# One decoder layer on eight cores: bias rows in one fp32r matmul, context load in two parts, copies moved to VectorE, work reordered

## Chip, cores, metric

One Trainium2 chip (trn2), all 8 cores, one batch element per core, no communication between them. The time is the device time in microseconds (us) of the slowest core for one execution.

## The reference

Per batch element, x is 256 tokens by 256 features, the context is 64 tokens by 256. Three sublayers, each followed by a layer norm of the sum:

```
x = LN(x + Attn(x))       16 heads of 16, 4 key/value heads, RoPE, causal softmax, biases on q, k, v, out
x = LN(x + Cross(x, ctx)) 16 heads; q from x, k and v from ctx; scores clipped to +-50, masked keys at -50;
                          delta = LN(rs * (ctx_out @ Wo.T + bo)) * gamma + beta, rs = clip(residual_scale, 0, 0.3)
x = LN(x + FFN(x))        y = relu(x @ up)^2 @ down + (x @ expert) * (sum of the two largest of x @ gate)
                          then LN(y) * gamma + beta
```

## The kernel before

The 256 tokens are two tiles t = 0, 1 of 128 tokens. Each of the five engines runs one fixed list of instructions in program order, written out by hand at the end of its block; semaphores tie them together. The order of these lists is therefore what decides who waits for whom. SP (SyncE) issues all loads at the start, one after another: `first` (half of x, half of the q/k/v weights, RoPE tables), `second`, `third`, `ctx_pack` (context, Wk, Wv, small columns, mask), `early` (bias rows, x), `proj`, `late`, `wup`, `wdn`.

PE (TensorE) first runs 31 filler matmuls (`keep_warm`, L428). Then it projects q, k, v (`project_qkv`, L455) in two parts of 192 columns per tile, so four groups; a bias matmul is part of each group (`bias_rows`, L446): a stationary 128 x 128 matrix `ones_k` whose row 0 is ones, times `bias_w`, whose row 0 is the bias and the rest zeros, both fp32. ACT (ScalarE) copies each group to `qk` (L857), DVE (VectorE) and POOL (GpSimd) rotate it (L1047, L1056, L319, L1066). To transpose with fp32r matmuls and keep fp32 exactness, q and k are stored as a rounded high part (ACT, `split_hi`, `split_k_hi`) and a remainder (DVE, `split_lo`, `split_k_lo`) side by side in `q_stk`, `k_stk`; PE transposes them against the identity (`turn_k` L486, `turn_q` L496), and ACT copies the results to `kz` and `qT` (`keep_k`, `keep_q`).

Scores are computed twice. `scores_for_max(n)`, n = 0 to 11 (L528, and L532 which adds the causal mask), is queries by keys; DVE takes the row maximum (`row_max`, L1103) into a spare column of `q_stk`. Then PE transposes the queries again with the maximum in them (`turn_q_max`, L496 into `bank_kt`), ACT copies them (`keep_q_max`, L857), and `scores(n)`, n = 0 to 11 (L551), gives keys by queries with the maximum already taken off. ACT exponentiates them (`exps`, L916), POOL masks the eight diagonal tiles (`causal`, L338). `sums` and `values` (L560) give softmax sums and weighted values; DVE takes reciprocals (`inverse_sums`, L1162) and products (`weighted`, L1177); `residual_out` (L589, L591) puts x plus the output bias, as high and low part, into the bank, and `project_out` (L594) adds the projection. Then `stats`, `spread`, POOL's `inverse_root` and `first_norm` give x1; PE transposes it (`turn_x1` L433), ACT copies it (x1T), and `project_xq` (L612) makes the cross queries.

The context keys and values are projected by `project_ctx` (L468, L473) in the opening, into one bank. ACT makes the block-diagonal keys `k_bd` from it (`keep_ctx_keys`, L904), DVE the values `v_bd` (`keep_ctx_values`, L1094). `cross_scores` (L635), `cross_exps` (L928), `clip` on DVE (L1158), `cross_sums` (L647), `cross_values` (L661), `bias_xout` (L589 and L591 with `bo_hi` and `bo_lo`, which are the output bias on all rows), `project_xout` (L594). The feed-forward part has `ffn_up` (L703) in fp32, `relu` and squares, `ffn_down_hi`/`ffn_down_lo` (L716, L730) as three fp32r products, and `expert` (L691), the expert and gate products, also as three fp32r products, which need the remainder `x2T_lo` (`x2_low`, L1205). Fillers (`keep_warm`) stand in the cross attention as well. At the very start DVE also clears all buffers that need zeros or ones.

## Time and profile before

| | us |
|---|---|
| median of 3 runs | 70.02 |
| lowest, highest | 69.81, 75.47 |
| the profiled execution's own time | 70.18 |
| its span, slowest core (core 0) | 68.5 |
| spans of the eight cores | 67.5 to 68.5 |
| PE, DVE, ACT, POOL busy in core 0 | 59.6, 47.8, 34.4, 30.4 |

The span runs from the first to the last instruction of a core; the execution's own time has 1.7 us more around it. All rows below are of core 0. Loads are under way from 1.7 to about 24 us; from then until the result is stored almost nothing is transferred.

### The profile page before, as it was taken

What the parts mean: (1) busy time and instruction counts of PE and PEld (TensorE: products, weight loads), DVE (VectorE), ACT (ScalarE), POOL (GpSimd) and SP (SyncE); (2) the same over time, 40 slices, a digit from 0 to 9 for tenths busy, and PEclk for the clock granted to TensorE, in tenths of its full rate; (3) what the DMA queues carried; (4) which work ended last, traced back from release to release, by engine and by line L of the source; (5) the groups of instructions that cost most, each with busy time, mean ns of one, the idle gap of its engine ahead of it and who ended that gap; (6) DMA issues with size and microseconds to landing.
All of it is one profiled execution on the core that took longest, in us unless ns stands there. A gap on an engine that the chain in (4) does not pass through costs nothing.

```text
span 68.5 us, 1581 instructions; the slowest of 8 cores (67.5 to 68.5 us)
## 1 busy us (share of the span) xinstructions
PE 59.6 (87%) x565; PEld 48.8 (71%) x565; DVE 47.8 (70%) x140; ACT 34.4 (50%) x82; POOL 30.4 (44%) x58
## 2 busy tenths in 40 slices
PE   1999999999998999998998988989999999995000
PEld 1999999798764547545567856969998999993000
DVE  3770667799999047377798677783888729988840
ACT  0600286949589999995170034219359456220010
POOL 5910343000049995969204540397339991033200
PEclk9999999999999999999999999999999999999955
DMA  0779999999995100000000000000000000000012
GB/s 0 205 220 192 267 263 291 316 314 324 334 344 220 43 5 0 0 10 0 0 0 0 14 0 0 0 0 10 0 0 0 0 0 0 0 0 0 0 66 87
DMA packets 1593, 6.04 MB, mean 88 GB/s; under 512 B 177, under 2 KB 690, under 8 KB 1330
## 3 DMA queue, kind: packets, MB, share of 16 engines
q1 hardware_dynamic: 1584, 5.94, 28.7%
q8 instruction: 4, 0.07, 0.4%
q14 instruction: 3, 0.02, 0.1%
q10 hardware_dynamic: 2, 0.00, 0.0%
HBM read 5.68 MB, written 0.26 MB: 87 GB/s over the span
## 4 chain that ended last, share of the span: by engine, by line
PE 57%; ACT 17%; DVE 15%; issue 4%; POOLq 1%; POOL 1%; DVEq 0%
PE bank_warm L428 7%; ACT probs L916 6%; PE tile_a L703 6%; PE tile_b L703 5%; PE tile_b L594 3%; ACT wdn_hi L857 3%; PE tile_a L528 3%; DVE bn L1109 2%; PE bank_s L551 2%; PE tile_a L455 2%; PE tile_b L528 2%; PE bank_s L455 2%; ACT k_bd L904 2%; PE bank_s L647 2%; DVE sx L1158 2%
## 5 line engine op out<-in xcount | busy, mean ns | idle before, releaser
L338 POOL TENSOR_SCALAR_AFFINE_SELECT probs<-probs 128x512 f32<-128x512 f32 x8 | 5.0, 634 | 9.5 <-ACT probs L916 9.4
L428 PE MATMUL bank_warm<-warm 128*128 128x128 bf16 x55 | 5.3, 273 | 1.4 <-DVE warm L1267 1.4
L349 POOL TENSOR_TENSOR wdn_lo<-wdn,wdn_hi 128x256 fp32r<-128x256 f32 x8 | 6.3, 812 | 0.5 <-ACT wdn_hi L857 0.5
L916 ACT ACTIVATE probs<-bank_s 128x512 f32<-128x512 f32 x10 | 5.7, 603 | 1.2 <-PE bank_s L551 1.1
L330 POOL TENSOR_TENSOR rstd_r<-mv_r,neghalf 128x1 f32<-128x1 f32 x4 | 2.2, 550 | 8.4 <-DVE mv_r L1120 8.3
L428 PEld LDWEIGHTS bank_warm<-warm 128*128 128x128 bf16 x55 | 4.6, 126 | 1.6 <-DVE warm L1267 1.4
L1162 DVE RECIPROCAL rec<-tile_b 128x128 f32<-128x128 f32 x4 | 3.7, 940 | 2.8 <-PE tile_b L560 2.8
L373 POOL TENSOR_TENSOR x_beta<-x,late 128x256 f32<-128x256 f32 x4 | 2.9, 731 | 3.4 <-DVE x L1128 3.4
L1103 DVE TENSOR_REDUCE q_stk<-tile_a 128x2 fp32r<-128x512 f32 (+1 forms) x6 | 4.1, 689 | 0.4
L319 POOL TENSOR_TENSOR rot_s<-qk,first 128x96 f32<-128x96 f32 (+1 forms) x4 | 1.9, 466 | 5.6 <-ACT qk L857 5.6
L551 PE MATMUL bank_s<-qT,kz 128*128 128x512 f32 x10 | 4.2, 456 | 0.2 <-ACT probs L916 0.2
L1103 DVE TENSOR_REDUCE q_stk<-tile_b 128x2 fp32r<-128x512 f32 (+1 forms) x6 | 4.1, 688 | 0.0
L703 PE MATMUL tile_a<-x2T,wup 128*128 128x128 f32 x32 | 4.0, 278 | 0.0
L703 PEld LDWEIGHTS tile_a<-x2T,wup 128*128 128x128 f32 x32 | 3.8, 192 | 0.2 <-ACT x2T L857 0.2
L703 PE MATMUL tile_b<-x2T,wup 128*128 128x128 f32 x32 | 3.9, 275 | 0.0
L1109 DVE BATCH_NORM_STATS2 bn<-tile_b 128x6 f32<-128x256 f32 x4 | 1.7, 430 | 2.9 <-PE tile_b L594 2.9
L703 PEld LDWEIGHTS tile_b<-x2T,wup 128*128 128x128 f32 x32 | 3.7, 192 | 0.0
L1047 DVE TENSOR_TENSOR rot_c<-qk,first 128x192 f32<-128x192 f32 (+1 forms) x4 | 1.3, 352 | 2.7 <-ACT qk L857 2.7
L560 PE MATMUL tile_b<-probs,ones_pad 128*32 128x256 f32 x48 | 3.2, 385 | 0.0
L560 PE MATMUL tile_a<-probs,v_pad 128*32 128x256 f32 x48 | 3.2, 381 | 0.0
L349 POOL TENSOR_TENSOR h_lo<-probs,h_hi 128x256 fp32r<-128x256 f32 x4 | 2.8, 736 | 0.0
L528 PE MATMUL tile_a<-kz,qT 128*128 128x256 f32 (+1 forms) x8 | 2.8, 386 | 0.0
(200 smaller groups left out, 183.3 us busy)
## 6 DMA issues: line engine op xcount, KB each, us to landing
wup<-up_dram SPq DMA_DIRECT2D x1, 1024.0 KB, 15.9
wdn<-down_dram SPq DMA_DIRECT2D x1, 1024.0 KB, 18.1
late<-late_dram SPq DMA_DIRECT2D x1, 776.0 KB, 14.6
proj<-proj_dram SPq DMA_DIRECT2D x1, 768.0 KB, 11.4
ctx_pack<-ctx_dram SPq DMA_DIRECT2D x1, 643.5 KB, 7.9
early<-early_dram SPq DMA_DIRECT2D x1, 640.5 KB, 9.8
first<-first_dram SPq DMA_DIRECT2D x1, 352.0 KB, 3.4
out_dram<-out_sb SPq DMA_DIRECT2D x2, 128.0 KB, 2.2
```

The lines of the kernel that those rows point to most:

```text
L338: pool.affine_select(out=tile, in_=tile, compare_op=ALU.is_ge, fill=0.0, base=0, pattern=[[0, R], [1, P]], channel_multiplier=-1)._wait_ge ...
L349: return pool.tensor_tensor(lo, whole, hi.bitcast(F32), ALU.subtract)
L373: pool.tensor_tensor(dst[:, t, :], src[:, t, :], row(beta), ALU.add)._wait_ge(done, t + 1).then_inc(dst_done, 1)
L428: filler = nc.tensor.matmul(bank_warm[:, 0:P], warm[:, :], warm[:, :], start=True, stop=True)
L528: part = nc.tensor.matmul(blocks[:, 2 * i:2 * i + 2, :], qT[:, gp, t, r * P:(r + 1) * P], kz[:, 2 * gp:2 * gp + 2, 0:keys], start=(i == 0) ...
L551: nc.tensor.matmul(out_bank[:, :], kz[:, g, kt * P:(kt + 1) * P], qT[:, g // 2, t, :], start=True, stop=True)._wait_ge(qmT_kept, 2 * t + g ...
L560: last = nc.tensor.matmul(out_bank[PAIR * g:PAIR * (g + 1), 0:C * P].rearrange("p (c q) -> p c q", q=P), weights(kt, g)[:, DH * (1 - odd): ...
L703: last = nc.tensor.matmul(up_units(t, j, j + 1), wup[:, c, j * P:(j + 1) * P], x2T[:, t, c, :], start=(c == 0), stop=(c == C - 1))
L916: nc.scalar.activation(probs[:, g, t + kt, :], exp_banks[n][:, :], ACT.Exp, scale=SCALE)._wait_ge(st_done, n + 1).then_inc(exp_done, 1)
L1103: nc.vector.tensor_reduce(q_stk[:, t, first:first + heads, AT_MAX], max_banks[n][:, :].rearrange("p (r k) -> p r k", k=keys), AX.X, ALU.ma ...
L1109: sums = nc.vector.bn_stats(bn[:, NORMS.index(name), t, 0:6], rows_of(name, t))
L1162: nc.vector.reciprocal(rec[:, t, c, :], tile_b[t][:, c * P:(c + 1) * P])._wait_ge(sum_done, t + 1).then_inc(rec_done, 1)
```

## The change

Bias: the two fp32 operands become fp32r. `ones_r` has ones in row 0 and row 32, `bias_r` has the rounded bias in row 0 and what rounding left in row 32; one full-height matmul adds both. The bias is loaded twice (rows 0 and 32 of `bias_b`), and DVE rounds it and forms the remainder (`bias_parts`). `bias_xout` does likewise with `bo_r`: one matmul instead of two. `bias_rows(1, 1)` moves ahead of `project_qkv(0, 1)`.

Context load: `ctx_pack` is split into `ctx_k` (context once, Wk, columns, mask; 647 columns) and `ctx_v` (context twice, Wv; 768 columns), and `ctx_v` is loaded behind `early`. `project_ctx(False)`, the keys, stays in the opening; `project_ctx(True)`, the values, goes behind `project_out(0, 1)`.

DVE takes over two of ACT's jobs: `keep_ctx_keys`, and the last query copy, `keep_q_max_v(1, 1)`, which stands behind the reciprocals and products of tile 0. Clearing of buffers moves from the start to later places in DVE's list. POOL copies v (`keep_v`) between its rotations and takes `down_low` and `expert_low` earlier. Many steps change places on all engines.

```diff
@@ bias, PE @@
-                bias = nc.tensor.matmul(qkv_banks[t][part][:, 0:PART], ones_k[:, :],
-                                        bias_w[:, part * PART:(part + 1) * PART], start=not closes, stop=closes)
+                bias = nc.tensor.matmul(qkv_banks[t][part][:, 0:PART], ones_r[:, :],
+                                        bias_r[:, part * PART:(part + 1) * PART], start=not closes, stop=closes)
                 if closes:
-                    bias._wait_ge(bias_in, 16)
+                    bias._wait_ge(bias_lo_done, 1)
@@ bias_xout, PE @@
-                    pe.wait_ge(bo_hi_done, 1)
                     pe.wait_ge(bo_lo_done, 1)
-                add_rows(t, bo_hi[:, :], bo_lo[:, :], xexp_done, 4 * t + 2)
+                nc.tensor.matmul(tile_b[t][:, 0:D], ones_r[:, :], bo_r[:, :], start=True,
+                                 stop=False)._wait_ge(xexp_done, 4 * t + 2)
@@ loads, SP @@
-            sp.dma_start(ctx_pack[:, :], ctx_d).then_inc(ctx_in, 16)
+            sp.dma_start(ctx_k[:, :], ctx_k_d).then_inc(ctx_k_in, 16)
             sp.dma_start(early[:, :], early_d).then_inc(early_in, 16)
+            sp.dma_start(ctx_v[:, :], ctx_v_d).then_inc(ctx_v_in, 16)
@@ POOL's list @@
             turned(0, 0)
             turned(0, 1)
+            keep_v(0)
             turned(1, 0)
             turned(1, 1)
+            keep_v(1)
...
@@ ACT's load and list @@
-            act.dma_start(bias_w[0:1, :], b_qkv)._wait_ge(bias_zero, 1).then_inc(bias_in, 16)
+            act.dma_start(bias_b[0:LOW + 1:LOW, :], b_qkv)._wait_ge(bias_zero, 1).then_inc(bias_in, 16)
...
             keep_qkv(1, 0)
+            keep_qkv(1, 1)
+            keep_k(0)
+            keep_q(0, 0)
             split_hi(0, 1)
-            keep_qkv(1, 1)
-            keep_q(0, 0)
+            split_hi(1, 0)
             split_k_hi(1)
-            keep_k(0)
-            split_hi(1, 0)
             split_hi(1, 1)
@@ DVE, new functions @@
+            def bias_parts():
+                nc.vector.tensor_copy(bias_r[:, :], bias_b[:, :])._wait_ge(bias_in, 16).then_inc(bias_hi_done, 1)
+                nc.vector.tensor_tensor(bias_r[LOW:LOW + 1, :], bias_b[LOW:LOW + 1, :],
+                                        bias_r[LOW:LOW + 1, :].bitcast(F32),
+                                        ALU.subtract)._wait_ge(bias_hi_done, 1).then_inc(bias_lo_done, 1)
+            def keep_q_max_v(t, gp):
+                nc.vector.tensor_copy(qT[:, gp, t, :], bank_kt[:, :])._wait_ge(qmT_done, 2 * t + gp + 1).then_inc(qmT_kept, 1)
+            def keep_ctx_keys():
+                dve.wait_ge(small_set, 1)
+                for c in range(C):
+                    for odd in range(2):
+                        last = nc.vector.tensor_scalar(k_bd[:, c, odd * S2:(odd + 1) * S2],
+                                                       bank_ctx_k[:, c * S2:(c + 1) * S2], cols[:, 4 + odd:5 + odd],
+                                                       bk_half[:, odd, c:c + 1], ALU.mult, ALU.add)
@@ DVE's list, middle @@
             weighted(attnT, rec, 0, 0, pv_done, rec_done, attn_done)
             weighted(attnT, rec, 1, 0, pv_done, rec_done, attn_done)
+            keep_q_max_v(1, 1)
+            bias_halves()
+            clip_bounds()
+            scaled_bias()
+            scaled_weights()
             stats("r1", 0)
             spread("r1", 0)
             first_norm(0)
-            scaled_weights()
+            keep_ctx_keys()
             keep_ctx_values()
@@ PE's list, feed-forward @@
             turn_x2(1)
-            ffn_down_hi(0, 0)
+            expert(0)
             ffn_up(1, 0)
             ffn_up(1, 1)
             ffn_up(1, 2)
             ffn_up(1, 3)
+            expert(1)
+            ffn_down_hi(0, 0)
```

PE's list from the row maximum's last matmul on. Before, in the order of the list (L551 is `scores`, L496 `turn_q_max`, L560 `sums` into tile_b and `values` into tile_a, L594 `project_out`):

```order
L551 MATMUL bank_s_1<-qT,kz 128x512
L496 MATMUL bank_kt<-ident_r,q_stk 128x128 x4
L551 MATMUL bank_s_0<-qT,kz 128x512
L551 MATMUL bank_s_1<-qT,kz 128x512
L560 MATMUL tile_b<-probs,ones_pad 32x256 x8
L560 MATMUL tile_a<-probs,v_pad 32x256 x8
L551 MATMUL tile_a<-qT,kz 128x512
L551 MATMUL tile_b<-qT,kz 128x512
L551 MATMUL bank_s_0<-qT,kz 128x512
L551 MATMUL bank_s_1<-qT,kz 128x512
L589 MATMUL tile_b<-xbo_hi,ident_r 128x256
L591 MATMUL tile_b<-xbo_lo,ident_r 128x256
```

The same place in the changed kernel (its L558 is `scores`, L503 `turn_q_max`, L567 `sums` and `values`, L596 and L598 `residual_out`):

```order
L567 MATMUL tile_b<-probs,ones_pad 32x256 x8
L567 MATMUL tile_a<-probs,v_pad 32x256 x8
L558 MATMUL bank_s_0<-qT,kz 128x512
L558 MATMUL bank_s_1<-qT,kz 128x512
L503 MATMUL bank_kt<-ident_r,q_stk 128x128 x4
L558 MATMUL bank_s_0<-qT,kz 128x512
L596 MATMUL tile_b<-xbo_hi,ident_r 128x256
L598 MATMUL tile_b<-xbo_lo,ident_r 128x256
L558 MATMUL bank_s_1<-qT,kz 128x512
L558 MATMUL tile_a<-qT,kz 128x512
L558 MATMUL tile_b<-qT,kz 128x512
```

The sums and values of tile 0 moved from behind score 7 to ahead of score 4.

ACT's list from the first copy with the maximum of tile 1 on, before (L857 with qT is `keep_q_max`, L916 `exps`, L904 `keep_ctx_keys`):

```order
L857 ACTIVATE qT<-bank_kt 128x512
L916 ACTIVATE probs<-bank_s_1 128x512
L916 ACTIVATE probs<-bank_s_0 128x512
L916 ACTIVATE probs<-bank_s_1 128x512
L857 ACTIVATE qT<-bank_kt 128x512
L904 ACTIVATE k_bd<-bank_warm,bk_half,ctx_pack 128x64 x4
L857 ACTIVATE xbo_hi<-x_bo 128x256
L916 ACTIVATE probs<-bank_s_0 128x512
```

And in the changed kernel (L865 copies, L912 `exps`):

```order
L912 ACTIVATE probs<-bank_s_1 128x512
L865 ACTIVATE weg_hi<-late 128x528
L865 ACTIVATE xbo_hi<-x_bo 128x256
L865 ACTIVATE qT<-bank_kt 128x512
L912 ACTIVATE probs<-bank_s_0 128x512
L912 ACTIVATE probs<-bank_s_1 128x512
L912 ACTIVATE probs<-bank_s_0 128x512
```

The context keys and the second copy left ACT's list; the expert weights' rounding and the rounding of x plus bias, which needs POOL's addition, now stand ahead of the first copy.

## Rows read from the trace of the kernel before

**Rows 1.** The page, part 1: busy us, share of the span, instructions.
```profile
PE 59.6 (87%) x565; PEld 48.8 (71%) x565; DVE 47.8 (70%) x140; ACT 34.4 (50%) x82; POOL 30.4 (44%) x58
```
**Rows 2.** Chain of waits, 6 to 14 us: start us, us, what.
```profile
6.25 0.64 PE tile_a L446 x2
6.89 0.62 PE tile_b L446 x2
7.51 0.33 PE bank_s L446 x2
...
11.46 0.89 PE bank_warm L468 x8
12.35 0.92 PE bank_warm L473 x4
13.27 0.45 PE tile_a L528 x2
...
13.95 0.23 PE tile_b L528 x2
```
**Rows 3.** Timeline of ACT: start us, us, engine, line, operation, tiles.
```profile
12.03 0.75 ACT L857 ACTIVATE kz<-bank_kt 64x256 fp32r<-64x256 f32 x2
```
**Rows 4.** Transfers: bias queue in 4 to 5 us; context load, us to landing.
```profile
q10 hardware_dynamic: 2, 0.00, 0.5%
...
ctx_pack<-ctx_dram SPq DMA_DIRECT2D x1, 643.5 KB, 7.9
```
**Rows 5.** Timeline of DVE, the last two row maxima.
```profile
21.15 0.69 DVE L1103 TENSOR_REDUCE q_stk<-tile_a 128x2 fp32r<-128x512 f32 x1
21.76 0.68 DVE L1103 TENSOR_REDUCE q_stk<-tile_b 128x2 fp32r<-128x512 f32 x1
```
**Rows 6.** Chain of waits, 19 to 32 us.
```profile
19.43 0.52 PE bank_s L551 x2
...
21.38 0.61 ACT probs L916
...
23.69 1.28 ACT k_bd L904 x4
...
29.37 2.08 ACT wdn_hi L857 x4
```
**Rows 7.** Timeline of all engines, 22 to 32 us; in brackets idle before, releaser.
```profile
23.20 0.60 ACT L857 ACTIVATE qT<-bank_kt 128x512 fp32r<-128x512 f32 x1
...
23.77 1.07 PE L560 MATMUL tile_b<-probs,ones_pad 128*32 128x256 f32 x16
23.90 1.41 POOL L345 TENSOR_TENSOR x_bo<-early 128x256 f32<-128x256 f32 x2
...
24.91 1.77 DVE L1162 RECIPROCAL rec<-tile_b 128x128 f32<-128x128 f32 x2 [2.47 <-PE tile_b L560]
...
26.60 0.42 DVE L1177 TENSOR_TENSOR attnT<-tile_a,rec 128x128 f32<-128x128 f32 x2
...
26.96 0.28 PE L591 MATMUL tile_b<-xbo_lo,ident_r 128*128 128x256 f32 x1
...
27.08 1.03 PE L594 MATMUL tile_b<-proj,attnT 128*128 128x256 f32 x4
...
31.77 0.49 PE L612 MATMUL tile_b<-x1T,proj 128*128 128x128 f32 x2 [0.27 <-ACT x1T L857]
```
**Rows 8.** Chain of waits, 43 us: the fillers ahead of the second cross sums.
```profile
43.33 0.80 PE bank_warm L428 x14
```
**Rows 9.** Timeline of DVE, last clip, and the first remainder of x2T.
```profile
43.46 0.31 DVE L1158 TENSOR_SCALAR sx<-sx,hi_clip 128x256 f32<-128x256 f32 x1
...
50.98 0.85 DVE L1205 TENSOR_TENSOR x2T_lo<-x2T,x2T_hi 128x256 fp32r<-128x256 f32 x1
```
**Rows 10.** Groups: line, engine, operation, tiles, count, busy us, mean ns.
```profile
L1201 DVE TENSOR_TENSOR h_lo<-probs,h_hi 128x256 fp32r<-128x256 f32 x4 | 1.6, 420 | 1.4 <-ACT h_hi L955 1.4
```
**Rows 11.** Who waited for whom: us in total, times, longest.
```profile
PEld tile_a L703 <- ACT x2T L857: 0.2, 1, 0.2
```

More of the change, by code:

```diff
@@ L772, in _ @@
             scores_for_max(10)
-            scores(3)
             scores_for_max(11)
+            sums(0, 0)
+            values(0, 0)
             scores(4)
@@ L778, in _ @@
             scores(6)
+            residual_out(0)
             scores(7)
-            sums(0, 0)
-            values(0, 0)
             scores(8)
@@ L897, in keep_q @@
                 copy(qT[:, gp, t, :], bank_q[gp][:, :])._wait_ge(qT_done, 2 * t + gp + 1).then_inc(qT_kept, 1)
-            def keep_ctx_keys():
-                act.wait_ge(small_set, 1)
-                for c in range(C):
-                    for odd in range(2):
-                        last = nc.scalar.activation(k_bd[:, c, odd * S2:(odd + 1) * S2],
-                                                    bank_ctx_k[:, c * S2:(c + 1) * S2], ACT.Identity,
-                                                    bias=bk_half[:, odd, c:c + 1], scale=cols[:, 4 + odd:5 + odd])
-                        if c == 0 and odd == 0:
-                            last._wait_ge(ctx_done, 1)
-                last.then_inc(kbd_done, 1)
             def keep_q_max(t, gp):
@@ L1008, in _ @@
             keep_xq_a(0)
+            bo_high()
             cross_exps(0, 0)
```

237 lines of the change are left out of this document (126 added, 111 removed).

## Prediction

> **What bounds the kernel now.** I read the page first. PE is busy 87% of the span [rows 1], so work that leaves PE or waits that end on PE are what can shorten it; but the chain of waits, read next, shows two stretches of different kind. From the start to 21.4 us the chain is PE alone: the four fp32 bias matmuls take 0.64, 0.62 and then 0.33 us each (the step from 0.62 to 0.33 is TensorE going from its 1.2 to its 2.4 GHz level at 7.5 us; the profile's own clock figure does not show it, the durations do), and the context projections take 0.89 (keys) and 0.92 us (values) directly ahead of the first score matmul at 13.27 [rows 2]. From 21.4 to 31.7 us the chain is mostly ACT: it writes the context keys (1.28), runs exponentials, rounds the down weights (2.08) [rows 6], and the timeline shows the copy of the last queries ahead of the keys (from 23.20 to 23.69) and PE waiting 0.27 us for ACT's x1T ahead of L612 at 31.77 [rows 7]. After that the order on all engines is nearly the same before and after, up to 43 us. Last I read the timelines of DVE and POOL: DVE waits 2.5 us ahead of its reciprocals at 24.91 [rows 7], so it has room exactly where ACT has none.
>
> **The change part by part.** I walk the new order with the old durations.
>
> *Bias.* Four fp32 matmuls of 192 columns cost 0.64 + 0.62 + 0.33 + 0.33 = 1.92 us [rows 2] (the fourth takes what the third takes). One fp32r matmul of 256 columns takes 0.12 us from start to start (26.96 to 27.08) [rows 7] at the high level, so twice that at the low one. For 192 columns I take 0.10 high, 0.17 low: about 0.7 us for the four, all still at the low level. Ends: nothing saved (0.33 high, 0.64 low, if fp32r ran as fp32 does) and 1.5 us saved. I take 1.2 us, near the fp32r row. The price is a new wait: PE now waits for DVE, which waits for the bias transfer. Its two packets move between 4 and 5 us [rows 4], by finer windows at 4.2 to 4.4; a cast of 384 columns and a one-row subtraction behind it, about 1.1 us by the DVE rows of 256 columns (0.42 each) [rows 10], end at about 5.6. PE needs them at 6.25. So 0.6 us of cover; if it were gone, the first copy by ACT, and all behind it, would be late by the lack.
>
> *Opening.* With 0.4 us off the first bias and more off the next, the last projection ends at about 9.2 us, a little under 1 us earlier. ACT now copies keys right behind it (0.75 us for the two halves [rows 3]) and the first queries (0.50), so PE can begin scores at about 10.9; PE fills the time with the context keys (0.89). Their load is now about half of 643.5 KB, which took 7.9 us [rows 4]: it lands between 8 and 10.3, where PE wants it at 9.9. Scores thus begin 2.4 us earlier, but this is not kept: DVE has the remaining rotations and one more row maximum ahead of the second key remainder. The twelve row maxima, one per 0.61 us [rows 5], then end at 21.0 to 21.1 instead of 22.44. Gain here 1.4.
>
> *Middle.* The group sums and values of the first token tile (L560) move ahead of scores 4 to 11. They need four masked tiles; exponential 3 comes at about 18.7 now, POOL's mask ends at 20.0, so the sums start at 20.2 instead of 23.77 [rows 7]. The rounding of x plus bias is now ahead of the third query copy on ACT, and waits for POOL's addition (0.7 us each [rows 7]) at about 20.7. ACT stands still for 0.8 us there, but PE is busy with sums and values until 22.1, so this costs nothing; without that cover it would cost its 0.8. The reciprocals (1.77) and two products (0.42) [rows 7] run 21.3 to 23.5 on DVE, and behind them stands the new copy of the last queries, 0.6 to 0.7 us by a row maximum over the same 512 columns [rows 5]. It ends at 24.15. Scores 8 to 11 wait for it: four at 0.26 [rows 6], then the output projection 1.03 [rows 7], end at 26.2 instead of 28.1. **Term 1: -1.9 us.** PE stands still for 0.6 us ahead of score 8. Queued behind the copy on DVE are bias halves, bounds and scaled weights (1.4 us), done at 25.6, before the norm needs DVE.
>
> *After the projection.* The context values (0.92) now stand on PE's path [rows 2]: **term 2: +0.9.** The keys' copy on DVE, about 1.0 us by the 1.28 that ACT takes [rows 6], lies beside PE's sums. ACT has lost four key copies, one query copy and one rounding, 2.1 us, and its weight rounding ends at 28.9, so PE's wait of 0.27 for x1T goes [rows 7]: **term 3: -0.3.** L612 starts at 30.5. Late next is PE itself, in every step up to 33.
>
> *Cross attention.* One bias matmul less per tile, 0.12 each; in the first tile 0.1 of it counts. In the second, eleven fillers stand before it and eight after instead of five and fourteen. The 14 fillers end at 44.13, while the clip that the sums wait for is done at 43.77 [rows 8, 9]; now PE is ready at 43.5 in old time. The reciprocal behind it is then held by DVE, so 0.2 of the 0.3 stays. **Term 4: -0.3.**
>
> *Feed-forward.* The gate products of tile 0 (six fp32r matmuls, 0.73) stand where four of the down products (0.48) stood, while ACT copies x2T. PE's load of the next up weights waited 0.2 us for that copy [rows 11]; the wait is now filled. **Term 5: -0.2.** The matmuls left behind are the same in number.
>
> The Trainium skill's page "SBUF — State Buffer", section "SBUF: two separate sides", speaks against this part: a DVE operation with two SBUF inputs and a GpSimd operation that reads SBUF exclude each other, and the one that starts first holds the ports to its end. The trace agrees: x2T_lo, started while POOL ran, took 0.85 us, and the same form in h_lo took 0.42 [rows 9, 10]. By the rule the first x2 remainder, which the gate products wait for, would come 0.4 late if POOL's addition of beta started first, and term 5 would be +0.2; if DVE starts first it stays -0.2. DVE has it directly behind the norm and POOL must first see the norm's semaphore, so I take the second.
>
> **Sum**: -1.9 + 0.9 - 0.3 - 0.3 - 0.2 = -1.8 us. The profiled execution took 70.18 us (span 68.5), so 68.4 on its own scale; the median of the runs, 70.02, is 0.16 lower, which makes 68.2. Against this each new wait restarts PE. The first pair of score matmuls, behind a wait, took 0.45 where the next pair took 0.23 [rows 2]; for one half of such a restart that I cannot place I give back 0.1. **Forecast 68.3 us**, 2.5% below 70.02, its own range 67.7 to 69.0.
>
> **Rivals.**
> Less is kept (69.2 us): the opening's gain is 0.5 instead of 1.4, because the bias matmuls at 192 columns cost as fp32 (1.2 us back) or the bias transfer or the key load comes late; PE's work then fixes the middle, as all five terms lean on it. For it: no row shows fp32r at 192 columns. Against: fp32r at 128 and 256 columns costs far below fp32.
> More is kept (67.2 us): PE's remaining waits close up: 1.2 us of bias work is gone, and about 1.7 us of waits that the walk leaves in PE's path (ahead of the first scores 0.9, ahead of score 8 0.6, small ones 0.2) could shrink by half. Against it: row maxima, one per 0.61, hold PE whatever it does [rows 5].
> The change does nothing (70.0 us): the chain through ACT is replaced by one of equal length through DVE, with the copies moved there costing what they cost on ACT and the 0.9 of term 2 on top. Against: DVE's idle 2.5 us at 24.91 [rows 7].
> Slower (71.5 us): the last queries' copy stands behind reciprocals that stand behind the sums, which wait for POOL's fourth mask; ACT stands behind POOL's addition in turn. Every us that the sums start later than 20.2 goes to score 8. The gain is used up at 22.1; at 23.7, where the sums start today, it is a loss of 1.5 us. It decides from 22.1 on. For it: three engines in a ring with a wait on each. Against: the fourth exponential must come 1.9 us later than I place it.
>
> **How the numbers follow.** Forecast 0.57, more 0.12, less 0.20, nothing 0.06, slower 0.05. A measurement of this kernel can tell about 2%, 1.4 us, from no change, so faster means below 68.6. That is all of "more" and most of the forecast's case, 0.50 of 0.57: 0.62. Within 2%: the rest of it, less and nothing: 0.33. Slower 0.05. The range 67.2 to 69.7 takes in both neighbours and leaves out nothing-gained and slower.
>
> **What would show it.** In the new profile: bias matmuls at 0.2 or less apiece with no PE idle ahead; first scores at about 11; row maxima ending at 21; sums starting near 20.2; PE idle of some 0.6 ahead of the eighth score, released by DVE's cast; the chain of waits from 22 to 31 through PE and DVE in place of ACT; L612 at 30.5. The sum is wrong if the bias matmuls are 0.3 or more, if the sums start after 21, if ACT still stands in the chain with more than 5% in that stretch, or if x2T_lo takes 0.8 us and PE waits ahead of the gate products.

## The result, and the profile after

| | us |
|---|---|
| changed kernel, median of 6 runs (lowest, highest) | 69.87 (68.86, 72.57) |
| kernel before in the same rounds, median of 6 | 70.12 (69.81, 75.47) |
| ratio to the kernel before, 95% interval | 0.9867 (0.9828 to 0.9906) |
| forecast 68.3 against 70.02 | 0.975 |

The change makes the kernel 1.3% faster, some 0.9 us: less than the 2% that the prediction asks of a clear change, and half of what was forecast. The ratio leaves out slow runs, three of the changed kernel's six, in each of which a single core was slow, the profiled one among them (core 6: 69.3 us at a granted clock of 0.952, the others 66.4 to 67.6), so the two medians lie closer together than the ratio says. I read core 0 and the medians over the cores.

From the span's start, in us; the medians are over the eight cores of one profiled execution each:

| start or end of | before, core 0 | after, core 0 | before, median | after, median |
|---|---|---|---|---|
| first scores | 13.25 | 11.40 | 12.83 | 11.23 |
| last row maximum (end) | 22.44 | 21.66 | 22.05 | 21.50 |
| first sums | 23.77 | 20.62 | 23.37 | 20.46 |
| first output projection (end) | 28.11 | 26.92 | 27.70 | 26.71 |
| cross queries | 31.77 | 31.12 | 31.37 | 30.91 |
| first cross sums | 36.26 | 35.60 | 35.86 | 35.40 |
| second cross sums | 44.06 | 43.17 | 43.66 | 42.96 |
| second tile's up products | 51.7 | 51.12 | 51.30 | 50.92 |
| last statistics of the feed-forward | 62.58 | 61.56 | 62.18 | 61.33 |
| DVE's last instruction (end) | 65.97 | 64.95 | 65.56 | 64.71 |

More than all that was gained in the end was gained ahead of the first scores: 1.6 to 1.85 us. Between them and the end of the projection 0.6 is lost, up to the cross queries 0.54 more, and 0.4 comes back behind. The stretches behind the first scores last the same on every core of an execution, within 0.1 us; the first scores themselves come at 10.80 to 11.47 on seven cores and at 13.69 on core 6.

Busy time on the page, part 1, which answers to [rows 1]; it is that of the slowest core, core 6. PE has 1.1 us less work, DVE 2.5 more, ACT 1.7 less.

```profile
PE 58.5 (84%) x559; PEld 47.8 (69%) x559; DVE 50.3 (73%) x148; ACT 32.7 (47%) x77; POOL 30.1 (43%) x58
```

The chain of waits of the changed kernel's core 0, up to the first scores (start us, us, what), which answers to [rows 2]:

```profile
1.96 5.83 DMA third<-third_dram
...
7.84 1.58 PE bank_s L458 x8
...
9.67 0.36 ACT kz L865
...
10.04 0.38 ACT kz L865
...
10.45 0.61 ACT qT L865
11.05 0.35 issue
11.40 0.47 PE tile_a L535 x2
```

Before, this chain was PE from end to end on core 0. Now it is the load `third` (the second half of x), 1.58 us of PE, ACT's copies of the keys (in two halves) and of the first queries, and 0.35 us until PE runs again. That the chain goes through `third` holds for cores 0, 2 and 5, where it landed late; what held the others stands in the part on why the prediction came out as it did. PE's timeline there (start us, us, engine, line, operation, tiles, in brackets idle before and releaser):

```profile
6.07 0.53 PE L449 MATMUL tile_a<-bias_r,ones_r 128*128 128x192 f32 x1
6.40 0.41 PE L449 MATMUL tile_b<-bias_r,ones_r 128*128 128x192 f32 x1
6.61 0.49 PE L449 MATMUL bank_s<-bias_r,ones_r 128*128 128x192 f32 x2
6.94 0.83 PE L458 MATMUL tile_b<-second,first 128*128 128x192 f32 x4
7.84 0.92 PE L458 MATMUL bank_s<-first,third 128*128 128x192 f32 x4
```

The four bias matmuls take 0.87 us from start to start (6.07 to 6.94); 1.92 was before, 0.7 the forecast. The middle of the same core, PE and DVE and ACT, which answers to [rows 7]:

```profile
21.23 0.42 ACT L865 ACTIVATE xbo_hi<-x_bo 128x256 fp32r<-128x256 f32 x1 [0.90 <-POOL x_bo L348]
...
23.02 1.09 ACT L912 ACTIVATE probs<-bank_s 128x512 f32<-128x512 f32 x2 [0.89 <-PE bank_s L558]
...
23.77 0.47 PE L558 MATMUL bank_s<-qT,kz 128*128 128x512 f32 x1 [0.15 <-ACT probs L912]
...
23.79 0.68 DVE L1110 CAST qT<-bank_kt 128x512 fp32r<-128x512 f32 x1
...
24.64 0.40 PE L558 MATMUL tile_a<-qT,kz 128*128 128x512 f32 x1
```

ACT's wait for POOL is there (0.90, forecast 0.8) and costs nothing. PE does not stand still ahead of score 8 (at 24.64), where 0.6 us was forecast: the scores ahead of it come later, as score 4 (22.49) and ACT's exponentials behind it do. The context values and the sums behind them, and the remainder of x2T and the addition of beta, which answer to [rows 9]:

```profile
26.75 1.03 PE L478 MATMUL bank_warm<-ctx_v 128*128 128x256 f32 x4
27.71 1.07 PE L567 MATMUL tile_b<-probs,ones_pad 128*32 128x256 f32 x16
28.89 0.44 PE L436 MATMUL tile_a<-ident,x 128*128 128x128 f32 x2
...
49.75 0.42 DVE L1245 TENSOR_TENSOR x2T_lo<-x2T,x2T_hi 128x256 fp32r<-128x256 f32 x1
...
49.92 0.84 POOL L376 TENSOR_TENSOR x_beta<-x,late 128x256 f32<-128x256 f32 x1 [2.17 <-DVE x L1168]
```

DVE starts first and takes 0.42; before it took 0.85 [rows 9].

### The profile page after: what moved, and what is told of

Its sections match the earlier page's. It is cut to its first block, busy times and chain, and to the rows that moved or that the text cites. A ratio compares the mean times of both kernels' runs of the same rounds, so it can differ in the third digit from the quotient of the medians.

```text
span 69.3 us, 1572 instructions; the slowest of 8 cores (66.4 to 69.3 us)
## 1 busy us (share of the span) xinstructions
PE 58.5 (84%) x559; PEld 47.8 (69%) x559; DVE 50.3 (73%) x148; ACT 32.7 (47%) x77; POOL 30.1 (43%) x58
## 3 DMA queue, kind: packets, MB, share of 16 engines
q1 hardware_dynamic: 1728, 6.01, 28.3%
## 4 chain that ended last, share of the span: by engine, by line
PE 45%; DVE 24%; ACT 11%; DMA 7%; issue 5%; POOL 3%; POOLq 1%; DVEq 0%
DMA bias_b<-b_qkv_dram 7%; PE tile_b L601 5%; PE bank_s L558 4%; ACT h_hi L951 4%; PE bank_s L458 4%; DVE bn L1149 3%; DVE sx L1198 3%; ACT probs L929 3%; PE tile_b L567 3%; PE tile_a L567 3%; DVE xrec L1206 3%; PE tile_a L535 3%; PE tile_b L710 3%; PE tile_a L710 3%; POOL rstd_r L333 2%
## 5 line engine op out<-in xcount | busy, mean ns | idle before, releaser
L912 ACT ACTIVATE probs<-bank_s 128x512 f32<-128x512 f32 x10 | 5.7, 603 | 1.8 <-PE bank_s L558 1.7
L352 POOL TENSOR_TENSOR wdn_lo<-wdn,wdn_hi 128x256 fp32r<-128x256 f32 x8 | 5.6, 732 | 0.0
L558 PE MATMUL bank_s<-qT,kz 128*128 128x512 f32 x10 | 4.4, 452 | 0.2 <-ACT probs L912 0.2
L567 PE MATMUL tile_b<-probs,ones_pad 128*32 128x256 f32 x48 | 3.2, 383 | 0.0
L567 PE MATMUL tile_a<-probs,v_pad 128*32 128x256 f32 x48 | 3.2, 383 | 0.0
```

The source lines that it names most:

```text
L352: return pool.tensor_tensor(lo, whole, hi.bitcast(F32), ALU.subtract)
L558: nc.tensor.matmul(out_bank[:, :], kz[:, g, kt * P:(kt + 1) * P], qT[:, g // 2, t, :], start=True, stop=True)._wait_ge(qmT_kept, 2 * t + g ...
L567: last = nc.tensor.matmul(out_bank[PAIR * g:PAIR * (g + 1), 0:C * P].rearrange("p (c q) -> p c q", q=P), weights(kt, g)[:, DH * (1 - odd): ...
L912: nc.scalar.activation(probs[:, g, t + kt, :], exp_banks[n][:, :], ACT.Exp, scale=SCALE)._wait_ge(st_done, n + 1).then_inc(exp_done, 1)
```

## The experiments

Each kernel was timed against the kernel before in five rounds. "First scores" and the like are medians over the eight cores of one profiled execution.

**e1: the bias back to fp32** (in the changed kernel; the rest stays)

```diff
@@ PE @@
-                bias = nc.tensor.matmul(qkv_banks[t][part][:, 0:PART], ones_r[:, :],
-                                        bias_r[:, part * PART:(part + 1) * PART], start=not closes, stop=closes)
+                bias = nc.tensor.matmul(qkv_banks[t][part][:, 0:PART], ones_f[:, :],
+                                        bias_b[:, part * PART:(part + 1) * PART], start=not closes, stop=closes)
                 if closes:
-                    bias._wait_ge(bias_lo_done, 1)
+                    bias._wait_ge(bias_in, 16)
@@ DVE @@
+            nc.vector.memset(ones_f[:, :], 0.0).then_inc(ones_r_zero, 1)
+            nc.vector.memset(ones_f[0:1, :], 1.0)._wait_ge(ones_r_zero, 1).then_inc(ones_r_set, 1)
...
-            bias_parts()
```

> The changed kernel with the four q/k/v bias matmuls in fp32 as before (the bias on rows 0 and 32, ones in row 0 only, so the second row adds nothing); DVE's rounding of the bias is gone. Theory 1 (PE's work in the opening carries through to the first scores and on): the bias matmuls take 1.9 us instead of 0.9 (6.25 to 7.15), first scores at about 12.1 instead of 11.4 on core 0, the whole 0.6 to 0.8 us slower than the changed kernel, so 0.995 to 1.0 of before. Theory 2 (the opening is bound by the rotation chain through ACT, DVE and POOL): first scores at most 0.3 later, the ratio stays at 0.987 to 0.991.

Ratio 0.9925 (0.9899 to 0.9952), between what the two theories said. First scores at 11.35 instead of 11.23. PE's timeline of its core 0 (`ones_f` lies in the buffer `out_sb`):

```profile
6.21 0.85 PE L450 MATMUL tile_a<-bias_b,out_sb 128*128 128x192 f32 x2
6.85 0.54 PE L450 MATMUL tile_b<-bias_b,out_sb 128*128 128x192 f32 x2
7.23 0.81 PE L450 MATMUL bank_s<-bias_b,out_sb 128*128 128x192 f32 x4
```

The four bias matmuls take 1.30 to 1.81 us from start to start, in the changed kernel 0.52 to 0.87, and yet the median of the first scores moves by only 0.11. Two things meet here. From ACT's first copy to the first scores it is 4.89 us (5.03 on one core), where the changed kernel has 4.42 at best, so fp32 costs 0.47 there. But the first bias matmul does not wait for DVE: it starts at 5.89 as the median, in the changed kernel at 6.10. The first scores spread more, 10.8 to 12.1, where on seven of the changed kernel's eight cores it was 10.80 to 11.47; a core whose TensorE is still at the 1.2 GHz level pays 0.64 instead of 0.33 us for a bias. The ratio is higher, but the two intervals touch.

**e7 and e11: the kernel before with the fp32r bias alone**, in e7 with the bias parts ahead of some of DVE's clears, in e11 behind all of them. As in the changed kernel, the bias is loaded twice, waits for `bias_lo_done`, and its fourth matmul stands ahead of `project_qkv(0, 1)`; everything else is as before. The rounded bias lies in the buffer `h_hi` here.

```diff
@@ DVE, e7 @@
             nc.vector.memset(ones_bd[:, :, :], 0.0).then_inc(bd_zero, 1)
+            nc.vector.tensor_copy(bias_r[:, :], bias_w[:, :])._wait_ge(bias_in, 16).then_inc(bias_hi_done, 1)
+            nc.vector.tensor_tensor(bias_r[32:33, :], bias_w[32:33, :], bias_r[32:33, :].bitcast(F32),
+                                    ALU.subtract)._wait_ge(bias_hi_done, 1).then_inc(bias_lo_done, 1)
@@ DVE, e11 @@
             nc.vector.memset(bn[:, :, :, 8:9], D * EPS).then_inc(bn_set, 1)
+            nc.vector.tensor_copy(bias_r[:, :], bias_w[:, :])._wait_ge(bias_in, 16).then_inc(bias_hi_done, 1)
+            nc.vector.tensor_tensor(bias_r[32:33, :], bias_w[32:33, :], bias_r[32:33, :].bitcast(F32),
+                                    ALU.subtract)._wait_ge(bias_hi_done, 1).then_inc(bias_lo_done, 1)
```

> The kernel before with nothing changed but the q/k/v bias: rounded row and remainder, one fp32r matmul per group, the fourth ahead of the second projection. Theory 1 (PE's 1.0 us saved in the opening reaches the first scores, because in the old order PE reaches them last): first scores 0.7 to 1.0 us earlier and everything behind shifts by the same, ratio 0.986 to 0.990, which is as much as the whole change. Theory 2 (the rotation chain and the context load, 7.9 us, hold the opening): less than 0.4 us, ratio 0.995 or more.

> The kernel before with the fp32r bias alone, once more, but with the bias parts behind all of DVE's clears instead of ahead of some. The first trial of this (bias parts ahead of 1.2 us of clears) was slower than before by 2.3%, its first scores 0.4 us later. Theory A (what was lost there is DVE's list: the first rotation began 0.5 to 0.9 us behind ACT's first copy because clears stood behind a cast that waits for the bias transfer): the rotations begin right behind ACT's first copy, the first scores come at 12.6 to 12.8 (0.0 to 0.2 earlier than before), ratio 0.995 to 1.0. That it gains so little although PE's bias work is about 1.2 us shorter would say that the opening is a chain copy, rotation, split, remainder, turn, copy, scores and not PE's work. Theory B (the wait of PE for the bias parts costs by itself, as PE falls idle and its clock drops): still 1.5% slower or more than before, PE idle ahead of the first bias matmul by over 0.8 us on most cores. Theory C (PE's work is what counts): first scores at 11.6 to 11.9, ratio 0.985.

e7: ratio 1.0226 (1.0185 to 1.0266), first scores at 13.19 instead of 12.83, so later and not earlier, which neither theory had. e11: ratio 1.0063 (1.0022 to 1.0104), first scores at 12.54. What e7 lost and e11 did not is in DVE's timeline of e7's core 0; the rotations stand behind all of this:

```profile
6.44 0.36 DVE L1278 CAST h_hi<-bias_w 128x384 fp32r<-128x384 f32 x1 [2.09 <-DMA bias_w<-b_qkv_dram]
6.83 0.55 DVE L1279 TENSOR_TENSOR h_hi<-bias_w,h_hi 1x384 fp32r<-1x384 f32 x1
...
7.78 0.40 DVE L1287 MEMSET ones_bd<- 64x8 f32 x4
...
8.38 0.33 DVE L1295 CAST ident_r<-ident 128x128 fp32r<-128x128 f32 x1
```

A cast that waits for a load holds up every clear behind it. With the clears ahead, the first scores come 0.28 us earlier than before on the median core, yet PE stands still for 0.48 ahead of the turn of the queries, which waits for DVE's remainder (PE, e11, core 7):

```profile
8.69 0.44 PE L488 MATMUL bank_kt<-ident_r,k_stk 128*128 128x128 f32 x2
9.61 0.66 PE L498 MATMUL tile_a<-ident_r,q_stk 128*128 128x128 f32 x4 [0.48 <-DVE q_stk L1081]
```

So the fp32r bias is worth about 0.3 us there without the new order, by one execution of each. And still the kernel is 0.6% slower, not faster. In six of e11's runs, those of 70.4 to 70.8 us, one or two cores took 68.6 to 69.2 us while the others took about 67.8, as before, and the slowest core sets the time. The traces show what can hold up a single core: on two of e11's eight cores the bias transfer landed late and PE stood still for 1.41 and 1.18 us ahead of its first bias matmul, and these two have the longest spans of the eight (68.3 and 68.1):

```profile
7.02 0.36 PE L448 MATMUL tile_a<-h_hi,ones_k 128*128 128x192 f32 x1 [1.41 <-DVE h_hi L1293]
```

The changed kernel has the same weak spot. On core 6 of its profile, DVE's cast waited 2.72 us for the bias and PE 1.81 for DVE:

```profile
6.35 0.36 DVE L1065 CAST bias_r<-bias_b 128x384 fp32r<-128x384 f32 x1 [2.72 <-DMA bias_b<-b_qkv_dram]
...
7.35 0.35 PE L449 MATMUL tile_a<-bias_r,ones_r 128*128 128x192 f32 x1 [1.81 <-DVE bias_r L1066]
```

In the profiles of the changed kernel and of the nine experiments that keep its bias, 6 of 80 cores began their first bias matmul at 6.98 or later; before, the latest of eight was at 6.71, in e1 at 6.37. e11's three theories: the rotations are what e7 lost (A, first scores within 0.06 of what it says), but A put the total at 0.995 to 1.0; the wait of PE (B) is real on two cores, but the total is better than B said; PE's work (C) is refuted. That late bias transfers make the 0.6% is likely and not shown: the profiled execution of e11 took 69.84 us, no more than the kernel before, and its slower runs have no trace.

**e10: DVE's clears back in front**, where DVE waits for the bias

```diff
+            clear_blocks()
+            clear_values()
+            ones_blocks()
+            norm_constants()
             bias_parts()
...
-            clear_blocks()
...
-            clear_values()
             row_max(1)
-            ones_blocks()
             row_max(2)
...
-            norm_constants()
```

> Undoes one part of the change alone: DVE's clears (blocks, values, ones, norm constants; about 1.4 us of small instructions) go back to the front, where DVE waits 1.2 to 1.5 us for the bias transfer, instead of into and around the row maxima. Theory A (the opening's gain is lost on DVE: in the changed kernel the first scores stand 1.6 to 1.85 us earlier, but the row maxima end only 0.6 to 0.8 earlier, since clears of about 0.8 us stand between the first three of them): first scores unchanged within 0.1, the last row maximum ends 0.4 to 0.7 earlier (about 20.9 to 21.1 as median of the cores), and the total falls by 0.3 to 0.6, to a ratio of about 0.98 to 0.983. Theory B (PE feeds the row maxima and sets their pace; DVE merely waits 0.4 ahead of the fourth): the last row maximum ends where it did, within 0.1, ratio 0.987. Theory C (the clears delay the bias parts and with them the first copies): first scores 0.2 to 0.4 later, the total no better.

Ratio 0.9884 (0.9848 to 0.9921). First scores 11.11, last row maximum 21.37: 10.26 us apart, to the hundredth what it is in the changed kernel. Theory A is refuted and B holds; DVE only waits longer ahead of its fourth maximum (0.85 on core 0, 0.44 in the changed kernel):

```profile
15.79 0.69 DVE L1143 TENSOR_REDUCE q_stk<-tile_b 128x4 fp32r<-128x512 f32 x1 [0.85 <-PE tile_b L539]
```

From the first scores on it is PE's list that sets the row maxima, and not one maximum per 0.61 us of DVE; the chain of waits of the changed kernel's core 0 is PE alone from 11.40 to 23.00.

**e4: scores 4 and 5 ahead of the values**, and ACT's third query copy ahead of its two roundings

```diff
@@ PE @@
             sums(0, 0)
-            values(0, 0)
             scores(4)
             scores(5)
+            values(0, 0)
@@ ACT @@
             exps(3)
+            keep_q_max(1, 0)
             expert_high()
             xbo_high(0)
-            keep_q_max(1, 0)
```

> The changed kernel with scores 4 and 5 ahead of values of tile 0 on PE, and on ACT the third query copy ahead of the two roundings. Theory B (the term 1 fell short by 0.7 us because score 4 came only behind sums and values at 22.5, and from there scores and exponentials wait on each other through two banks): exponential 4 at about 22.1 instead of 23.0, output projection ends at 26.2 to 26.4 instead of 26.9, the whole 0.5 us faster than the changed kernel, ratio about 0.980. Theory A (DVE's copy is the gate): values come 0.5 later, DVE's products and the copy behind them are the same or later, nothing gained: 0.987 or more.

Ratio 0.991 (0.9876 to 0.9944). The exponentials of score 4 begin 1 us earlier (21.8), but from the first scores to the end of the projection it is 15.45 instead of 15.48, so theory B's earlier end did not come. PE and DVE of its core 3, ahead of score 8:

```profile
23.64 0.69 DVE L1110 CAST qT<-bank_kt 128x512 fp32r<-128x512 f32 x1
...
24.39 0.50 PE L558 MATMUL tile_a<-qT,kz 128*128 128x512 f32 x1
```

Score 8 now starts right behind the copy, which ends at 24.33.

**e6: DVE's copy of the last queries twice** (once into a spare buffer), and **e3: this copy on ACT**, behind `exps(5)`

```diff
@@ DVE, e6 @@
+            def copy_twice():
+                nc.vector.tensor_copy(spare[:, :], bank_kt[:, :])._wait_ge(qmT_done, 4)
+                keep_q_max_v(1, 1)
...
-            keep_q_max_v(1, 1)
+            copy_twice()
@@ DVE, e3 @@
-            keep_q_max_v(1, 1)
@@ ACT, e3 @@
             exps(5)
+            keep_q_max(1, 1)
             exps(6)
```

> The changed kernel with DVE's copy of the last queries done twice, first into a spare buffer. Theory A (this copy gates score 8, as predicted): the output projection ends 0.6 us later and so does everything behind it, ratio 0.994 to 0.997. Theory B (the ring of scores 4 to 7 and their exponentials is the gate and the copy has room): less than 0.3 us later, ratio 0.987 to 0.991.

> The changed kernel with the last query copy back on ACT, behind exponential 5. Theory A (DVE's copy at 23.79 to 24.47 gates scores 8 to 11, as the prediction had it): ACT copies at about 24.0 to 24.6, no later than DVE, and its exponentials 6 to 11 come 0.5 later each, project_out ends 0.3 to 0.5 later: ratio 0.991 to 0.995. Theory B (scores 4 to 7 and their exponentials are the gate, ACT being busy from 23.0 on): the same 0.5 us later since it adds to ACT in its busiest stretch. Both say slower; where it costs nothing, neither the copy nor ACT is the bound of the stretch.

e6: ratio 0.9917 (0.9901 to 0.9933); that stretch is 15.78 instead of 15.48, so 0.60 us of copy cost 0.30, and PE stands still for 0.39 ahead of score 8 (`h_hi` is the spare buffer):

```profile
24.02 0.68 DVE L1114 CAST h_hi<-bank_kt 128x512 fp32r<-128x512 f32 x1
24.61 0.68 DVE L1111 CAST qT<-bank_kt 128x512 fp32r<-128x512 f32 x1
...
25.35 0.51 PE L559 MATMUL tile_a<-qT,kz 128*128 128x512 f32 x1 [0.39 <-DVE qT L1111]
```

DVE's copy had 0.3 us to spare. e3: ratio 0.9962 (0.9933 to 0.9991); the stretch is 15.66, 0.18 longer, so DVE is the better place for the copy, by little. The rest of e3's loss is far from the edit: from the last statistics to the end all its cores took 3.71 us, not 3.39. DVE's residual there starts 0.37 us behind the end of POOL's root (0.04 in the changed kernel) with the same instructions around it. I have no cause for that.

**e2, e9 and e8: the context values.** e2 puts them back into the opening (and `ctx_v` ahead of `early`), e9 turns x1 behind the values of tile 1 instead of ahead, e8 does both.

```diff
@@ PE, e2 and e8 @@
             project_ctx(False)
+            project_ctx(True)
...
             project_out(0, 1)
-            project_ctx(True)
@@ PE, e9 and e8 @@
             sums(1, 1)
-            turn_x1(0)
             values(1, 1)
+            turn_x1(0)
```

> The changed kernel with the context values projected in the opening directly behind the keys, their load issued ahead of early. Theory 1 (PE work in the opening is paid, and so is PE work behind the output projection): the first scores come about 0.5 later, since 0.9 us of work goes into a wait of 0.5, and the wait plus 0.8 behind the output projection go; the sums of both: within 0.3 us of the changed kernel, ratio 0.984 to 0.991. Theory 2 (the middle does not feel the opening, being held by the ring of scores and exponentials behind the sums): 0.5 us or more faster than the changed kernel, ratio 0.980 or less. If the load comes late, PE idles ahead of L478 and the whole is slower than 0.991.

> The changed kernel with only the transposes of x1 of tile 0 moved behind the values of tile 1. Theory 1: the wait of 0.2 us ahead of the transposes goes and nothing takes its place, ACT being free: 4.2 us becomes 4.0, ratio 0.984 to 0.987. Theory 2 (ACT's copy of x1T comes too late again, as in the kernel before): 4.2 or more, ratio 0.987 to 0.992.

> As e2 (context values in the opening), and on PE the transposes of x1 of tile 0 behind the values of tile 1 again, as the kernel before had them. Theory 1 (in the changed kernel the 0.82 us of context values stand beside the norm of tile 0, for which PE would otherwise wait, since the transposes are now ahead of the values): from the end of the output projection to L612's place the time falls from 4.2 to 3.3 us, and with e2's 0.4 lost in the opening the whole is 0.5 us faster than the changed kernel, ratio 0.979 to 0.984. Theory 2 (the context values cost their 0.82 us of PE wherever they are): e2 would have been as fast as the changed kernel; it was 0.6 slower, so this one can be at most as fast as e2, 0.995, plus what a later transpose adds.

| | end of projection to cross queries | to first cross sums | first scores | ratio |
|---|---|---|---|---|
| changed kernel | 4.20 | 8.69 | 11.23 | 0.9867 |
| e2 | 4.20 | 8.69 | 11.61 | 0.9953 (0.9925 to 0.9981) |
| e9 | 4.03 | 8.63 | 11.18 | 0.9892 (0.9859 to 0.9924) |
| e8 | 3.59 | 8.61 | 11.50 | no ratio; median 70.62 (69.12 to 74.58) |

In e2 taking 0.9 us of matmuls off PE's path saved nothing, and its ratio is worse than either theory said. PE waits for POOL's mask and then for the norm instead (core 0):

```profile
27.32 1.07 PE L567 MATMUL tile_b<-probs,ones_pad 128*32 128x256 f32 x16 [0.35 <-POOL probs L341]
28.93 0.44 PE L436 MATMUL tile_a<-ident,x 128*128 128x128 f32 x2 [0.54 <-DVE x L1168]
```

The first scores came 0.4 later in e2, of which 0.27 is the path: from ACT's first copy it is 4.69 us on its cores 1, 3 and 7 instead of 4.42. The rest came with bias transfers that landed later in that execution. e9's stretch is what its first theory said, its ratio what the second said. With both moves (e8) the cross queries come 0.6 us earlier, two thirds of what theory 1 said, and the cross sums less than 0.1. In e8's core 0, DVE has one unbroken list between the norm and the clip. The low row of the output bias takes 0.83 us there, beside POOL's remainders of the down weights, which end at 33.88; in the changed kernel it starts at 33.74, 0.10 ahead of their end, and takes 0.42:

```profile
32.21 0.95 DVE L1202 RECIPROCAL rec<-tile_b 128x128 f32<-128x128 f32 x1
...
33.33 0.83 DVE L1249 TENSOR_TENSOR bo_r<-bo_rs,bo_r 1x256 fp32r<-1x256 f32 x1
...
34.40 1.13 DVE L1198 TENSOR_SCALAR sx<-sx,hi_clip 128x256 f32<-128x256 f32 x4
```

**e12: e8 with the keys' copy ahead of the first norm, and e13: e12 with three moves more**

```diff
@@ DVE, e12 and e13 @@
+            keep_ctx_keys()
             stats("r1", 0)
...
             first_norm(0)
-            keep_ctx_keys()
             keep_ctx_values()
@@ DVE, e13 @@
             inverse_sums(0, 0)
+            keep_q_max_v(1, 1)
             inverse_sums(1, 0)
...
-            keep_q_max_v(1, 1)
...
             keep_ctx_values()
+            bo_low()
             inverse_sums(0, 1)
...
-            bo_low()
             weighted(attnT, rec, 1, 1, pv_done, rec_done, attn_done)
@@ PE, e13 @@
             sums(0, 0)
-            values(0, 0)
             scores(4)
             scores(5)
             turn_q_max(1, 1)
+            values(0, 0)
@@ ACT, e13, beside e4's move @@
             xbo_high(1)
+            bo_high()
...
-            down_high(3)
...
             keep_xq_a(0)
-            bo_high()
+            down_high(3)
```

> The changed kernel with the context values projected in the opening and the turn of the first norm's result behind the values (as tried before: the query projection came 0.6 us earlier, but the cross sums only 0.07), and now DVE's copy of the context keys (1.09 us) ahead of the first norm's statistics, where DVE stood idle for 0.9, instead of behind the norm. Theory A (behind the first norm DVE's list sets the time of the cross sums: keys, values, two reciprocals, product, clip): the norm comes 0.1 to 0.25 later, the cross sums 0.5 to 0.9 earlier against that trial, total ratio about 0.985. Theory B (PE or ACT sets it): cross sums within 0.15 of that trial, later if the norm's delay goes through.

> The trial with the context values in the opening and the keys' copy ahead of the norm, and three moves more: (1) the low row of the cross attention's bias (0.84 to 0.99 us on DVE in these trials, 0.42 in the changed kernel) moves from between the second tile's products, where the clip and so the cross sums stand behind it, to ahead of the first reciprocal, where DVE stood idle for 0.98, with ACT's rounding of it ahead of the down weights; (2) scores 4 and 5 and the turn of the last queries ahead of the values; (3) DVE's copy of the last queries between the two reciprocals. Theory A (DVE's list between the first norm and the cross sums is the gate): the stretch from the end of the output projection to the first cross sums falls from 8.63 us (median of the cores; 8.68 in the changed kernel) to 7.9 to 8.2. Theory B (ACT and PE set it): 8.5 or more. Theory C (score 8 waits for the copy as much as for the exponentials, so only both moves together shorten the middle): first scores to the end of the output projection falls from 15.45 to 14.9 to 15.3; if the exponentials or the masks alone set it, 15.4. With A and C the total is a ratio of about 0.978 to 0.982, with neither 0.988.

e12: ratio 0.9879 (0.9844 to 0.9914); from the projection to the cross sums 8.63, as in e8. The 1.09 us of keys are gone from DVE's list behind the norm, and DVE idles 0.98 for PE's sums instead (theory B). e13: median 70.75 of 6 runs (69.48 to 71.28), before 69.83 (69.61 to 72.12), no ratio. Moving the bias's low row brought the stretch to 8.39, a third to half of what theory A said. The other two moves made the middle longer, 15.86 instead of 15.45: the residual's first matmul now waits for the second reciprocal, which stands behind the copy (core 1):

```profile
25.45 0.39 PE L596 MATMUL tile_b<-xbo_hi,ident_r 128*128 128x256 f32 x1 [0.21 <-DVE rec L1202]
```

Theory C is refuted. No version measured here is shown to be faster than the changed kernel; the ratios of e9, e10 and e12 lie within its interval.

## Why the prediction came out as it did

The measured ratio makes 69.1 us of 70.02. That is inside the stated range (67.2 to 69.7), just outside the forecast's own (67.7 to 69.0), and not below 68.6, to which the prediction gave a chance of 0.62.

*Opening, in term 1: the step that failed.* It said first scores 2.4 us earlier (13.27 to 10.9). On core 0 it was 1.85, on the median core 1.59. Two errors lie in it. First, the bias: "I take 1.2 us" was the price on core 0, where TensorE reached its higher level only at 7.5 us. In the chain of waits of core 6 of the same execution, which the prediction did not look at, they take 0.33 or 0.34 each, 1.33 in all:

```profile
6.26 0.34 PE tile_a L446 x2
6.60 0.33 PE tile_b L446 x2
6.92 0.33 PE bank_s L446 x2
...
7.90 0.33 PE bank_s L446 x2
```

In the changed kernel the four take 0.52 (core 7) to 0.87 us (core 0), so the fp32r price of 0.7 was right and 0.5 to 0.8 was to be saved on most cores. This alone is 0.44 of the 0.81 missing on the medians: the kernel before has its first scores at 13.27 on core 0 and at 12.83 on the median core. Second, the walk lets all that the bias saves reach the end of the last projection (9.2), and ACT's copies stand right behind it (1.7 us to the scores). Once PE's list is shorter, other things end the waits. On core 0 the last projection ended at 9.42, since `third` landed only at 7.79, and from there to the scores it was 1.98 us: the copy of that group, the copies of keys and queries, and 0.35 of restart. The two orders with either bias, medians over the cores, show how little of the bias arrives:

| order, bias | ACT's first copy | from it to the first scores | first scores |
|---|---|---|---|
| old, fp32 (before) | 6.78 | 6.06 | 12.83 |
| old, fp32r (e11) | 6.58 | 5.95 | 12.54 |
| new, fp32 (e1) | 6.46 | 4.89 | 11.35 |
| new, fp32r (changed kernel) | 6.58 | 4.55 | 11.23 |

The new order shortens the middle column by 1.2 to 1.4 us, the fp32r bias by 0.1 to 0.3. In the last row the stretch is 4.42 or 4.43 on cores 1, 3, 4 and 7, and what holds it is a chain through the engines: ACT's first copy, rotation on DVE, high part on ACT, remainder on DVE, turn on PE, three copies by ACT, and PE's restart. PE turns keys and queries 0.05 us behind DVE's two remainders (core 7):

```profile
8.30 0.22 DVE L1097 TENSOR_TENSOR k_stk<-qk_rot,k_stk 128x64 fp32r<-128x64 f32 x1 [0.38 <-ACT k_stk L865]
8.58 0.44 PE L493 MATMUL bank_kt<-ident_r,k_stk 128*128 128x128 f32 x2
...
8.61 0.29 DVE L1105 TENSOR_TENSOR q_stk<-qk_rot,q_stk 128x128 fp32r<-128x128 f32 x1
8.95 0.66 PE L503 MATMUL tile_a<-ident_r,q_stk 128*128 128x128 f32 x4
```

In e1, with 0.65 us more of PE's work between the copy and the turn (three bias matmuls at 0.33 and not at 0.11), the turn stands 0.15 to 0.17 behind the remainder on all cores, so there it is PE that holds it. On cores 0, 2 and 5 of the changed kernel it is 4.66 to 5.22: `third` landed late, and the turn comes 0.2 to 0.8 behind the remainder. Of the new order's 1.2 to 1.4 us, the context values are 0.27 (e2). How the rest divides between the turns taken out of PE's list ahead of the scores and the copies of the keys and first queries put first on ACT, no run shows.

*The cover of the bias transfer* was given as 0.6 us, and there is none. The first bias matmul starts 0.05 or 0.06 us behind DVE's subtraction on five of the changed kernel's eight cores (6.01 and 6.07 on core 0), and so it does, within 0.07, on 66 of the 80 cores of the ten kernels that have this bias. ACT's first copy and the chain behind it thus begin with the bias load, 0.94 us of cast and subtraction, and a matmul. DVE's cast began at 5.07 on core 0, the issue of the load took ACT 1.07 us (0.50 before, with one row), and the load lands late on some cores. This is the "bias transfer comes late" of the rival "less is kept". On the median core it costs the 0.2 us between the first bias matmuls of e1 and of the changed kernel; on single cores it is over 1 us, and such a core can be the slowest of its execution (core 6 here, 69.3 us).

*Middle.* From the first scores to the end of the projection 15.3 us was forecast, and 15.5 was measured, so 0.5 forecast and 0.6 measured were given back. The order of the steps was right: sums at 20.62 (20.2), ACT's wait for POOL 0.90 (0.8) at no cost, score 8 behind DVE's copy. But "row maxima, one per 0.61, hold PE whatever it does" was wrong: PE holds them (e10). And the 0.6 of idle ahead of score 8 was not there; score 8 has two gates within 0.3 us of each other, DVE's copy and the scores that ACT's exponentials release (e4, e6). The ring, with sums at 20.62, stayed well clear of 22.1, from where the slower case begins.

*Terms 2 and 3*, +0.9 and -0.3: together +0.6 forecast, +0.54 measured. The size is right and the reason only partly. PE does run the values on its path and no longer waits for x1T, but with them gone nothing is gained unless the turn of x1 moves too (e2, e8): they fill a gap that PE has there anyway. That the sum came out is luck in this part.

*Term 4*, -0.3: from the cross queries to the second cross sums -0.24. *Term 5*, -0.2: from the second cross sums to the last statistics -0.15. The remainder of x2T took 0.42 us, as DVE started first. The Trainium skill's page "SBUF — State Buffer", section "SBUF: two separate sides", says that the first to start holds the ports for its whole instruction. The traces agree on DVE's side: 0.42 when first, 0.85 when POOL was first [rows 9]. On POOL's side they agree in part: its addition, started 0.17 us behind, took 0.84, which is 0.10 more than when it was first, in the kernel before, while a full wait until DVE's end at 50.17 would be 0.25:

```profile
50.81 0.74 POOL L373 TENSOR_TENSOR x_beta<-x,late 128x256 f32<-128x256 f32 x1 [2.17 <-DVE x L1128]
```

The same happened where I had not looked: 0.42 against 0.83 us for the bias's low row in e8.

Sum on the medians: -1.59 + 0.60 + 0.54 - 0.01 - 0.23 - 0.15 = -0.84, forecast -1.8. Of the 0.96 missing, 0.8 is the opening and the rest the middle. The rival "less is kept" (69.2 us) named the outcome. Of its reasons, fp32r at the price of fp32 was wrong, the late bias transfer was right for a small part, and the greater part was in no rival: the price read on a core at the lower level, and the chain through the engines that ends the wait once PE's list is shorter.

## What to carry to other kernels

Price a saving on a stretch by who would end the last wait once the saving is made, not by the busiest engine: the opening looked like PE from end to end, but a chain through three engines lay close behind, and it took over. To find it, measure from a start to an end that all cores share: a distance that is the same on several cores to 0.01 us (4.42 here), with one engine starting 0.05 us behind another's end, shows the chain. The page shows the slowest core; look at the same rows on the fastest before taking a price from them. A wait for a small load put ahead of a shared start needs the worst landing as its cover, not the usual one: where the slowest of eight cores is the metric, a kernel can win 0.28 us on the median core and lose 0.6% in all, as e11 did.

## What the runs showed of the hardware

- A load of 3 KB, issued at the same place in the list, let DVE's cast start at 4.80 to 5.12 us on seven cores of the changed kernel and at 6.35 on the eighth; in all ten kernels with this bias it was 4.48 to 5.99 on 75 cores and 6.08 to 6.35 on five. The load `third` (128 KB) landed 3.8 to 4.0 us after its issue on cores 1, 3, 4 and 7 of the changed kernel and 5.6 to 5.9 on the other four; PE waited up to 0.69 for it.
- On core 6 of the changed kernel PE stood still for 1.81 us, and groups of four fp32 matmuls with 192 columns then took 1.3 to 1.5 us where core 0 took 0.81 to 0.92. The granted clock fell behind that stop: it was 0.50 from 9 to 11 us (the page, part 2, 40 slices of 1.73 us, in tenths):

```profile
PEclk9999856999999999999999999999999999999955
```

- One fp32r matmul with 192 columns takes 0.11 us from start to start at the higher level and 0.2 to 0.33 for the first ones on a core at the lower; fp32 takes 0.33 and 0.64.
- PE starts 0.35 us behind the end of the ACT copy that it waits for (11.05 to 11.40), and 0.05 us behind the end of the DVE instruction that it waits for (6.01 to 6.07, 8.90 to 8.95).
